# Gated linear attention of a six-layer block: scans over pairs of tokens, one sequence after the other

### What is the reference?

```python
def step(state, inp):
    qq, kk, vv, gg = inp
    state = state * gg[..., None] + kk[..., :, None] * vv[..., None, :]
    out = jnp.einsum('bhd,bhde->bhe', qq, state)
    return (state, out)
...
q = _split_heads(inputs @ Wq, DK)
k = _split_heads(inputs @ Wk * SCALE, DK)
kg = _split_heads(inputs @ Wg1 @ Wg2, DK)
v = _split_heads(inputs @ Wv, DV)
gate = jax.nn.silu(inputs @ Wg + bg)
log_gate = jax.nn.log_sigmoid(kg) / GATE_NORM
o = _gla_scan(q, k, v, log_gate)
mu = jnp.mean(o, axis=-1, keepdims=True)
var = jnp.var(o, axis=-1, keepdims=True)
o = (o - mu) * lax.rsqrt(var + EPS)
o = o.transpose(0, 2, 1, 3).reshape(B, L, D)
return gate * o @ Wo
...
x = _layernorm(x + _L1_attn_ref(x, ...), axis=-1)
```

### What was edited?

The layer's body is written anew.

- Tokens are taken in pairs. The scan has 512 steps per unit, over the product of the two decays and `kv` summed over the pair (with the even token's key multiplied by the odd token's decay). That sum is a new operation, on VectorE for even units and on GpSimd for odd ones.
- The odd token's output comes from the state of its pair. The even token's comes from the state before its pair, with the query multiplied by its own decay, plus its own key-times-query times the value (`own`), which one matmul with the identity per 8 units puts into the accumulator.
- All 16 units of the first sequence come first. The gate projections run between its units, and its mean, variance, gating, output projection, residual sum and layer norm between the units of the second. The second sequence's end follows the last scan.
- The two small decay projections are multiplied together first, once (`w_kg`).
- Projections read every second token, and the normalised result is written to every second token.
- The layer norm is done inside, and the separate function isn't called for this layer.

```diff
...
+    HALF = S // 2
...
+    PER_SEQ = ROUNDS * WIDE
+    NU = B * PER_SEQ
+    TSEQ = SEQ_TILES
+    PAIRS = TSEQ // 2
+    QS = TSEQ // QUARTER
...
+    PROJ = [("k", 0), ("k", 1)] + [("kg", g) for g in range(G)] + [("k", 2), ("k", 3)] + [("q", g) for g in range(G)]
+    VALUES = [("v%d" % i, 2 * b + z) for b in range(B) for z in (1, 0) for i in range(KT)]
+    PROJ += VALUES
...
+    PE_ORDER = [("g1_turned", 0, 0), ("k", 0, 0), ("w_kg", 0, 0)]
+    for what, g in PROJ[1:]:
+        if (what, g) == ("v0", 0) or (what, g) == ("v0", 2):
+            PE_ORDER += [("both", g // 2, 0)]
+        PE_ORDER += [(what, g, 0)]
+    PE_ORDER += [("values", 0, 0), ("values", 1, 0)]
+    BETWEEN_PE = {2 * j + 1: [GATES[j]] for j in range(len(GATES))}
+    BETWEEN_PE.update({17: [("mean", 0, 0)], 18: [("mean", 1, 0)], 20: [("var", 0, 0)], 21: [("var", 1, 0)]})
+    BETWEEN_PE.update({25 + p: [("out", p, 0)] for p in range(PAIRS)})
+    BETWEEN_PE.update({30: [("x_chan", 0, 0)], 31: [("x_chan", 0, 1)]})
+    for n in range(NU):
+        if n + 2 < NU:
+            PE_ORDER += [("values", n + 2, 0)]
+        if n > 0:
+            PE_ORDER += [("outputs", n - 1, 0)]
+        PE_ORDER += BETWEEN_PE.get(n, [])
+    PE_ORDER += [("outputs", NU - 1, 0), ("x_chan", 1, 0), ("x_chan", 1, 1), ("mean", 2, 0), ("mean", 3, 0), ("var", 2, 0), ("var", 3, 0)]
+    PE_ORDER += [("out", PAIRS + p, 0) for p in range(PAIRS)] + [("x_chan", 2 + j, k) for j in range(QS) for k in range(KT)]
...
+    ACT_ORDER += GATES[:4] + [("o", 0, 0)] + GATES[4:] + [("o", 0, 1)]
+    ACT_ORDER += [("square", 0, 0), ("square", 1, 0), ("log_var", 0, 0), ("log_var", 1, 0), ("rstd", 0, 0), ("rstd", 1, 0), ("o", 1, 0)]
+    ACT_ORDER += [("x_copy", 0, 0), ("x_copy", 0, 1), ("o", 1, 1), ("x_copy", 1, 0), ("x_copy", 1, 1)]
+    ACT_ORDER += [(what, g, 0) for what in ("square", "log_var", "rstd") for g in (2, 3)]
+    ACT_ORDER += [("x_copy", 2 + j, k) for j in range(QS) for k in range(KT)]
...
+    DVE_ORDER = [("spread", 0, 0), ("of_head", 0, 0), ("average", 0, 0), ("k", 0, 0), ("k", 1, 0), ("abs", 0, 0), ("k", 2, 0), ("k", 3, 0),
+                 ("log", 0, 0)] + [("q", g, 0) for g in range(G)] + [("k_next", 0, 0), ("decay_pair", 0, 0)]
+    for what, g in VALUES:
+        DVE_ORDER += [("low" + what, g, 0)] + ([("own" + what, g, 0)] if g % 2 == 0 else [])
+    DVE_ORDER += [("product", 0, 0), ("sum", 0, 0)]
+    BETWEEN_DVE = {18: [("centre", 0, 0)], 19: [("centre", 1, 0)], 23: [("norm", 0, 0)], 24: [("norm", 1, 0)], 28: [("statistics", 0, 0)],
+                   29: [("scaled", 0, 0)], 30: [("statistics", 1, 0)], 31: [("scaled", 1, 0)]}
+    for p in range(PAIRS):
+        BETWEEN_DVE[26 + p] = [("add", 2 * p, 0), ("add", 2 * p + 1, 0)] + BETWEEN_DVE.get(26 + p, [])
+    for n in range(NU):
+        if n + 1 < NU:
+            DVE_ORDER += [("product", n + 1, 0)] + ([("sum", n + 1, 0)] if (n + 1) % 2 == 0 else [])
+        DVE_ORDER += [("scan", n, 0)] + BETWEEN_DVE.get(n, [])
+    DVE_ORDER += [("centre", 2, 0), ("centre", 3, 0), ("norm", 2, 0), ("norm", 3, 0)]
+    for q in range(QS):
+        DVE_ORDER += [("add", TSEQ + q * QUARTER + t, 0) for t in range(QUARTER)] + [("statistics", QS + q, 0)]
+    DVE_ORDER += [("scaled", QS + q, 0) for q in range(QS)]
...
+    POOL_ORDER = [("both", 0, 0), ("both", 1, 0), ("q_next", 0, 0)]
+    BETWEEN_POOL = {20: [("gated", 0, 0)], 21: [("gated", 1, 0)], 28: [("power", 0, 0)], 30: [("power", 1, 0)]}
+    for n in range(NU):
+        POOL_ORDER += ([("sum", n + 1, 0)] if n + 1 < NU and (n + 1) % 2 == 1 else []) + [("q_state", n, 0)] + BETWEEN_POOL.get(n, [])
+    POOL_ORDER += [("gated", 2, 0), ("gated", 3, 0), ("power", 2, 0), ("power", 3, 0)]
...
+        def tokens(k, g):
+            b, z = g // 2, g % 2
+            return core.xT[:, k, b * S:(b + 1) * S].rearrange("p (m z) -> p z m", z=2)[:, z, :]
...
+        def states_before_and_of(n):
+            here = state[:, n % 2, 0:HALF]
+            return bass.AP(here.tensor, here.offset, [here.ap[0], [1, 2], here.ap[-1]])
...
+                elif what == "values":
+                    b, i, e = unit(g)
+                    pe.wait_ge(by_dve, DVE_AT["product", g - 2, 0] if g >= 2 else DVE_AT["ownv%d" % (KT - 1), 2 * (B - 1), 0])
+                    quad = (i * WIDE + e) // QUAD
+                    for z in range(2):
+                        done = nc.tensor.matmul(ring[:, 2 * (g % 2) + z, :], spread[:, e % QUAD, :], v_split[:, quad, columns(2 * b + z)],
+                                                start=True, stop=True)
+                elif what == "outputs":
+                    b, i, e = unit(g)
+                    if e == 0:
+                        if g >= WIDE:
+                            pe.wait_ge(by_act, ACT_AT["o", (g - WIDE) // PER_SEQ, (g - WIDE) % PER_SEQ // WIDE])
+                        nc.tensor.matmul(acc[:, 0, :], core.ident[:, :], tmp[:, KT * b + i, :], start=True, stop=False)
+                    pe.wait_ge(by_pool, POOL_AT["q_state", g, 0])
+                    for z in range(2):
+                        done = nc.tensor.matmul(acc[:, z, :], collect[:, e, :], qs[:, g % 2, z, :],
+                                                start=(e == 0 and z == 1), stop=(e == WIDE - 1))
...
+                    for t in range(QUARTER):
+                        tile = g * QUARTER + t
+                        pe.wait_ge(core.ln_sems[3], TILES * core.nth + tile + 1)
+                        done = nc.tensor.transpose(x_bank(g, a)[:, t * P:(t + 1) * P], core.x[:, tile, a * P:(a + 1) * P], core.ident[:, :])
...
+                elif what == "q_next":
+                    pool.wait_ge(by_act, ACT_AT["decay", 0, 0])
+                    pool.wait_ge(by_pool, POOL_AT["both", B - 1, 0])
+                    done = nc.gpsimd.tensor_tensor(qT[:, :, 0, :], qT[:, :, 0, :], decay[:, :, 0, :], ALU.mult)
+                elif what == "sum":
+                    pool.wait_ge(by_dve, DVE_AT["product", g, 0])
+                    done = nc.gpsimd.tensor_tensor(kv[:, g % 2, 0, :], kv[:, g % 2, 0, :], kv[:, g % 2, 1, :], ALU.add)
+                elif what == "q_state":
+                    pool.wait_ge(by_dve, DVE_AT["scan", g, 0])
+                    if g == 0:
+                        pool.wait_ge(by_pool, POOL_AT["q_next", 0, 0])
+                        pool.wait_ge(by_dve, DVE_AT["q", G - 1, 0])
+                    if g >= 2:
+                        pool.wait_ge(by_pe, PE_AT["outputs", g - 2, 0])
+                    done = nc.gpsimd.tensor_tensor(qs[:, g % 2, :, :], states_before_and_of(g), qT[:, unit(g)[0], :, :], ALU.mult)
...
+                elif what == "k_next":
+                    dve.wait_ge(by_pool, POOL_AT["both", B - 1, 0])
+                    dve.wait_ge(by_dve, DVE_AT["k", G - 1, 0])
+                    dve.wait_ge(by_act, ACT_AT["decay", 0, 0])
+                    done = nc.vector.tensor_tensor(kT[:, :, 0, :], kT[:, :, 0, :], decay[:, :, 1, :], ALU.mult)
+                elif what == "decay_pair":
+                    done = nc.vector.tensor_tensor(decay_pair[:, :, :], decay[:, :, 0, :], decay[:, :, 1, :], ALU.mult)
...
+                elif what[:3] == "own":
+                    dve.wait_ge(by_act, ACT_AT["both", g // 2, 0])
+                    dve.wait_ge(by_dve, DVE_AT["log", 0, 0])
+                    done = nc.vector.tensor_tensor(tmp[:, KT * (g // 2) + int(what[-1]), :], ring[:, BANK_OF[what[3:], g], :],
+                                                   both_spread[:, g // 2, :], ALU.mult)
+                elif what == "product":
+                    dve.wait_ge(by_pe, PE_AT["values", g, 0])
+                    if g == 0:
+                        dve.wait_ge(by_dve, DVE_AT["k_next", 0, 0])
+                    if g >= 2:
+                        dve.wait_ge(by_dve, DVE_AT["scan", g - 2, 0])
+                    done = nc.vector.tensor_tensor(kv[:, g % 2, :, :], ring[:, 2 * (g % 2):2 * (g % 2) + 2, :], kT[:, unit(g)[0], :, :], ALU.mult)
+                elif what == "sum":
+                    dve.wait_ge(by_dve, DVE_AT["product", g, 0])
+                    done = nc.vector.tensor_tensor(kv[:, g % 2, 0, :], kv[:, g % 2, 0, :], kv[:, g % 2, 1, :], ALU.add)
+                elif what == "scan":
+                    if g % 2 == 0:
+                        dve.wait_ge(by_dve, DVE_AT["sum", g, 0])
+                    else:
+                        dve.wait_ge(by_pool, POOL_AT["sum", g, 0])
+                    if g >= 2:
+                        dve.wait_ge(by_pool, POOL_AT["q_state", g - 2, 0])
+                    else:
+                        dve.wait_ge(setup, SETUP)
+                    done = nc.vector.tensor_tensor_scan(state[:, g % 2, 1:1 + HALF], decay_pair[:, unit(g)[0], :], kv[:, g % 2, 0, :], 0.0,
+                                                        ALU.mult, ALU.add)
...
+                elif what == "norm":
+                    dve.wait_ge(by_pool, POOL_AT["gated", g | 1, 0])
```

(237 more changed lines are left out.)

163 lines of the change are left out of this document (51 added, 112 removed).

### What did one profiled run look like?

How to read it: one execution, slowest core, us unless ns; L and a number is a source line. 1 busy time by engine, 2 the same in 40 slices (tenths; PEclk the granted TensorE clock), 3 DMA queues, 4 the chain that set the end, 5 groups by cost and what they waited for, 6 DMA issues and landing times. The chain is left out here.

```text
span 1675.5 us, 22082 instructions
## 1 busy us (share of the span) xinstructions
PE 1424.8 (85%) x6865; PEld 875.0 (52%) x6865; DVE 991.1 (59%) x1986; ACT 588.3 (35%) x1110; POOL 689.6 (41%) x980
## 2 busy tenths in 40 slices
PE   7999999999999888899989987666868999549960
PEld 4555555565555486445447653222344455349950
DVE  4666556665566266656562048999176666636646
ACT  2544444444444333133431242000431433137630
POOL 3777887778877914100120011555341002320026
PEclk9999999999999989999999998887989999769985
DMA  3232113121131314721000000000034310154514
GB/s 93 65 99 54 45 38 70 43 52 45 38 69 38 115 64 87 171 55 24 2 0 1 1 0 0 0 0 0 1 73 84 59 21 26 51 173 145 155 57 126
DMA packets 73614, 93.92 MB, mean 56 GB/s; under 512 B 15026, under 2 KB 50883, under 8 KB 73155
## 3 DMA queue, kind: packets, MB, share of 16 engines
q1 hardware_dynamic: 70034, 84.30, 20.5%
q0 software_dynamic: 3072, 8.39, 1.6%
q10 hardware_dynamic: 432, 0.26, 0.0%
HBM read 46.00 MB, written 16.91 MB: 38 GB/s over the span
## 5 line engine op out<-in xcount | busy, mean ns | idle before, releaser
L727 ACT ACTIVATE x_tok<-mla_banks 128x512 f32<-128x512 f32 (+3 forms) x384 | 168.7, 489 | 295.9 <-PE mla_banks L620 283.9
L502 POOL TENSOR_TENSOR mla_sums_by_key<-mla_sums_by_key,x_tok 128x512 f32<-128x512 f32 (+3 forms) x256 | 225.4, 903 | 25.2 <-POOL x_tok L479 11.8
L176 POOL TENSOR_TENSOR ln_rstd<-ln_var_eps,minus_half 128x4 f32<-128x4 f32 x24 | 25.2, 1076 | 347.8 <-DVE ln_var_eps L168 347.8
L800 DVE TENSOR_REDUCE mla_part_max<-mla_banks 128x1 f32<-128x512 f32 (+3 forms) x256 | 132.5, 578 | 59.8 <-PE mla_banks L562 33.9
L636 PE MATMUL mla_banks<-x_tok,mla_v_tok 128*64 128x512 f32 (+3 forms) x768 | 146.4, 502 | 20.4 <-POOL x_tok L479 19.5
L619 PE MATMUL mla_banks<-mla_q_split,mla_k_high 128*128 128x512 f32 (+3 forms) x384 | 147.5, 392 | 0.5 <-DMA mla_q_and_shift<-mla_shift_rows 0.2
L1418 ACT ACTIVATE x_scratch<-x_banks 128x512 f32<-128x512 f32 x160 | 91.0, 599 | 149.7 <-PE x_banks L1344 110.2
L620 PE MATMUL mla_banks<-mla_q_and_shift,mla_k_low_and_one 128*128 128x512 f32 (+3 forms) x384 | 130.3, 348 | 0.0
L1912 PE MATMUL gla_acc<-gla_q_state,gla_collect 128*128 128x512 f32 x128 | 82.7, 780 | 49.6 <-POOL gla_q_state L1988 49.5
L1988 POOL TENSOR_TENSOR gla_q_state<-gla_state,gla_q_chan 128x1024 f32<-128x1024 f32 x32 | 77.1, 2410 | 112.3 <-DVE gla_state L2109 112.3
L1490 DVE TENSOR_REDUCE x_neg_max<-x_banks 128x2 f32<-128x308 f32 x256 | 105.9, 471 | 27.1 <-PE x_banks L1294 26.2
(11 more groups left out here) (281 smaller groups left out, 3179.9 us busy)
## 6 DMA issues: line engine op xcount, KB each, us to landing
mla_k_high<-mla_k_high SPq DMA_DIRECT2D x64, 128.0 KB, 2.3
mla_q_and_shift<-mla_q_split SPq DMA_DIRECT2D x64, 128.0 KB, 2.3
mla_inv_sum<-mla_inverse_sums SPq DMA_DIRECT2D x32, 256.0 KB, 3.9
x_q_stack<-x_chan_high SPq DMA_DIRECT2D x64, 128.0 KB
moe_w<-in_moe_w SPq DMA_DIRECT2D x16, 512.0 KB, 4.4
rows_by_expert<-zeros SPq DMA_DIRECT2D x10, 512.0 KB, 4.1
moe_x_expert<-rows_by_expert SPq DMA_DIRECT2D x8, 640.0 KB, 5.7
results_by_expert<-moe_y_expert SPq DMA_DIRECT2D x8, 640.0 KB, 3.7
```

What stands on the lines that cost most here:

```text
L502: nc.gpsimd.tensor_tensor(so_far, before, pT[:, slot + h, 0:n], ALU.add).then_inc(add_done, 1)
L727: nc.scalar.activation(pT[:, c % PR, 0:n], ring_t[:, c % TR, 0:n], ACT.Exp).then_inc(exp_done, 1)
L800: nc.vector.tensor_reduce(dst, side_bank(at)[:, 0:size], AX, ALU.max, negate=True).then_inc(n_free, 1)
```

### How long did it take before?

| | before |
|---|---|
| median of 3 runs | 1681.46 us (1681.27 to 1682.5) |
| profiled execution | 1677.2 us, span 1675.5 us |
| VectorE busy over the span | 991.1 us (59%) |
| TensorE matmuls busy over the span | 1424.8 us (85%) |
| mean granted TensorE clock | 0.932 of full speed |
| gated linear attention and its layer norm | 984 to 1242 us of the span |

### What happened to the run time?

Change in run time: -1.5%.

The changed kernel takes 1655.73 us (median of 4 runs, 1653.37 to 1656.38), the kernel before 1681.37 us beside it. The ratio is 0.9848, 95% interval 0.9832 to 0.9864. The forecast was 1636 us, between 1620 and 1652.

The account below looks back on a forecast made before the run. The prediction took VectorE to bound the units. Gains of 19 us (units) and 31 (end), less 3 (start), sum to 47 us; with some likely lost in waits between engines, it forecast 1636 us, between 1620 and 1652.

Parts of the forecast that it names:

- the prediction's count of VectorE's work: VectorE's work per unit: 4.5 us before (product 1.22, scan 3.30), about 3.27 us with pairs.
- VectorE's own work bounds the units: In the units: VectorE is the bound, busy 142.02 of 147 us, against TensorE 96.71 and GpSimd 73.58.
- a scan over pairs takes 1.67 us, a sum 0.69 us, and a unit about 3.27 us on VectorE: VectorE in the units: half the scan steps, product unchanged, a 512-element sum every second unit; about 3.27 us per unit.
- GpSimd, at about 3.0 us per unit, has slack: GpSimd in the units: 2.35 us plus half of a sum of 1.2, about 3.0 us per unit.
- TensorE comes close and makes the first sixteen units 3.6 us each: First sixteen units: TensorE with gate projections about 3.4 us per unit; with buffers two deep, 3.6 counted.
- the units gain 19 us: All units, including the first sequence's end: from 147 to about 128 us, a gain of 19.
- the 47 us added up: Whole layer: units gain 19 us, end gains 31, start loses 3; 47 us, nearly all on the path.
- 58 was forecast: First sixteen units: 3.6 us per unit, 58 us in all.
- 14.5 plus 3: Second sixteen units: half of the end's 28.96 us of VectorE work, 14.5, plus 3 us for stalls.
- the end shrinks by 31 us: After the last scan: one sequence remains, work halves, the chain of single steps stays; 69 us to 38.
- the start loses 3 us: Projections ahead of the first unit: lose a step, gain key, decay and own-value products; 42 us to about 45.
- TensorE might be held at 1.2 GHz in the units and turn the change into a loss: Rival in the units: TensorE work takes 218 us instead of 147, kernel about 1720 us; chance of slower 0.04.

### Why the prediction missed: the units are paced by VectorE and GpSimd taking turns

The main cause: in the units, VectorE's scan and sums, which read two operands from SBUF, and GpSimd's instructions, which read SBUF too, run one after the other. The changed kernel puts 8.42 us of such work into every pair of units where the old one put 9.16 us, so halving the scan's steps gained 0.37 us per unit, where the prediction's count of VectorE's work fell by 1.2. Two variants of the changed kernel show it: both make all sums on VectorE and split the product, and they differ only in where one operand of the sum lies. With it in PSUM the kernel took 1637.26 us and its units 123.5, with both operands in SBUF 1652.16 and 137.3.

**That VectorE's own work bounds the units: wrong, and the step that failed.** It was read from VectorE being busy 142.02 of 147 us, but that busy time held waits. The scan of 1024 tokens showed 3.30 us; when GpSimd's query product in the kernel before was cut to half the tokens, the same scan took 2.28 us, the units came every 3.525 us instead of every 4.58, and the kernel took 1645.31 us (one run). The trace of the kernel before held the sign: its first scan, with no query product to meet, took 2.28 us, and the second 3.42.

**That a scan over pairs takes 1.67 us, a sum 0.69 us, and a unit about 3.27 us on VectorE: wrong as a pace.** Undisturbed the scan takes 1.21 us and the sum 0.69, which with half a sum and the product of 1.22 us makes about 2.78 us a unit. In the changed kernel they averaged 1.75 and 1.85 us, since they waited for GpSimd, and that 1.75 lies near the 1.67 is luck. Over 32 scans and 16 sums this is 17 and 19 us of waiting, by 1.75 less 1.21 and 1.85 less 0.69.

**That GpSimd, at about 3.0 us per unit, has slack: wrong.** Its sums took 2.14 us instead of 1.2, by waiting for the scan, and its query product stood in the chain of every unit: a pair of units is two query products, a sum on either engine and two scans in a row.

**That TensorE comes close and makes the first sixteen units 3.6 us each: wrong.** They took about 4.2 us each. With half of the gate projections left out of the changed kernel TensorE did 6.1 us less in the units, which took 142.1 us instead of 142.4, and the kernel took 1655.32 us.

**That the units gain 19 us: wrong, they gained nothing** (141.9 us before, 142.4 after). That is 19.5 of the 26 us by which the profiled gain of 20.8 us falls short of the 47 added up. The first sixteen took 66.7 us where 58 was forecast, the rest, with the first sequence's end inside, 75.7 where 70 was. So that end added 9.0 us, where 14.5 plus 3 was counted, and this second error, whose cause stays open, hid part of the first by luck. With one operand of every sum in PSUM the units took 123.5 us, where 128 was forecast.

**That the end shrinks by 31 us: right in mechanism and nearly in size.** It went from 69.4 to 40.0 us, 29.4 less, and carries the whole gain.

**That the start loses 3 us: right in mechanism, 5.0 us in size.** Part of it is again the taking of turns: the product of the two decays, 1024 elements with both operands in SBUF, took 3.41 us on VectorE beside a product of 3.36 us on GpSimd. The product of key and decay, of the same shape and also from SBUF, took 1.23 us just ahead of it: it had begun before GpSimd's product, and GpSimd waited.

**That TensorE might be held at 1.2 GHz in the units and turn the change into a loss: did not happen.** The granted clock there was 0.90 of full speed, after 0.81 before, while TensorE's busy time rose from 94.5 to 115.0 us.

The page "SBUF — State Buffer" of the Trainium skill, section "Who interferes with whom", states: "A DVE instruction with two SBUF inputs contends with a GpSimd instruction that reads SBUF" (DVE is VectorE). The section "Summary: rules for kernel authors" of that page of the Trainium skill adds that of two such instructions the one that issues second is blocked until the first finishes. The traces agree: in the changed kernel a sum that takes 0.69 us alone ended 0.55 us after the GpSimd instruction that it met, a scan that takes 1.21 us alone ended 1.08 us after its own, and products with one input in PSUM kept their 1.22 us.

### What carries over to other kernels?

Before you call an engine the bound by its busy share, compare the longest and shortest records of one instruction: here a scan that took 2.28 us once and 3.33 us otherwise was waiting inside its record. Where VectorE's instructions read two operands from SBUF while GpSimd's read SBUF, add up both as if they were one engine, and count no gain for work moved from one to the other: with half of the sums on GpSimd the kernel took 1655.73 us, and with all on VectorE, the product split in two, 1652.16. A VectorE operand left in PSUM takes an instruction out of that sum: here it was worth 14.9 us of 1652.16.

### What did the runs show of the hardware?

- A scan behaves as an instruction with two SBUF inputs. It took 2.28 us for 1024 f32 elements and 1.21 us for 512 when it met no GpSimd instruction, and up to 3.42 and 3.37 us behind one.
- VectorE can write a product back over its own PSUM input: with the sums' operand in PSUM this took 688 ns for 512 elements, the same as the product's other half into SBUF (688 ns).
- A sum of 512 elements took 691 ns with one operand in PSUM, and in the changed kernel between 691 and 2560 ns with both in SBUF.
- The longest wait inside a sum's record was over twice the sum's own time (2560 ns against 691), and no idle time ahead of it pointed to GpSimd: the sums' row in the changed kernel shows 0.5 us idle for all sixteen.
